# The residual add of the delta stage: VectorE adds x to the output projection, in place of identity matmuls and ScalarE's copy

### Which function is being tuned?

```
x = L0_attn_hidden_states
xn = _layernorm(x, axis=-1)
x = x + _L0_attn_ref(xn, ...) + _L0_ffn_ref(xn, ...)
...
# in _L0_attn_ref, after the delta rule over chunks of 32 tokens:
branches = jnp.stack([fir_s, fir_l, delta_out, v], axis=-2)
...
wts = jax.nn.softmax(logits, axis=-1)
o = jnp.einsum('blhc,blhcd->blhd', wts, branches)
o = o * jax.lax.rsqrt(jnp.mean(o * o, axis=-1, keepdims=True) + 1e-05) * o_norm_w
return o.reshape(b, l, h * dv) @ o_proj_w.T
```

### What does the change do?

TensorE no longer adds x by a second matmul (identity times x) that accumulates into the same PSUM; project is one product for each of the 4 token tiles, and it no longer waits for x. ScalarE no longer copies the sum from PSUM to xres. VectorE gets one tensor_tensor of 128 x 512 elements per sequence, which reads the PSUM and x in xres and writes xres in place; it waits for the projection and for x, and signals x1_ready, for which the store and apply(b) wait. In VectorE's list both of them stand behind the transposes channels_k (L909) of the next pair, where there is one, and ahead of states(14).

```diff
--- before.py
+++ after.py
@@ -786,10 +786,6 @@
                 pair_up(pair_w[b], psA[b][:, :, 0])
                 pair_up(pair_u[b], psA[b][:, :, 1]).then_inc(kept_act[b], 1)
 
-            def keep_out(i, b):
-                act.wait_ge(out_made[b], START + i + 1)
-                A.copy(xres[b][:].rearrange("p t (c d) -> p (t c) d", d=C), psA[b][:, :, 1]).then_inc(x1_ready[b], 1)
-
             def head_squares(i, b):
                 act.wait_ge(head_in[b], START + 32 * (i + 1))
                 if not isinstance(i, int) or i:
@@ -862,9 +858,6 @@
                     deviations(i - 2)
                 if more:
                     beta_exp(i + 1)
-                if out:
-                    for b in range(2):
-                        keep_out(i - 3, b)
                 if mixing:
                     exps(i - 2)
                 if levels:
@@ -940,6 +933,12 @@
                 V.tensor_tensor(imq[b][:, :, 0], mask(2), psA[b][:, :, 0], ALU.subtract)
                 V.tensor_tensor(imq[b][:, :, 1], cm[b][:, 2], psA[b][:, :, 1], ALU.subtract
                                 ).then_inc(kept_dve[b], 1)
+
+            def add_x(i, b):
+                dve.wait_ge(out_made[b], START + i + 1)
+                dve.wait_ge(x_in[b], START + 16 * (i + 1))
+                res = xres[b][:].rearrange("p t (c d) -> p (t c) d", d=C)
+                V.tensor_tensor(res, psA[b][:, :, 1], res, ALU.add).then_inc(x1_ready[b], 1)
 
             def keep_state(i, u):
 
@@ -1066,6 +1065,9 @@
                     betas(i + 1)
                     for b in range(2):
                         channels_k(i + 1, b)
+                if out:
+                    for b in range(2):
+                        add_x(i - 3, b)
                 states(14)
                 if mixing:
                     logits(i - 2)
@@ -1152,12 +1154,9 @@
             def project(i, b):
 
                 wait(mixT_ready[b], START + i + 1)
-                wait(x_in[b], START + 16 * (i + 1))
                 for t in range(TILES):
                     out = psA[b][:, TILES * t:TILES * (t + 1), 1]
-                    mm(out, mixT[b][:, bass.ts(t, P)], w_o[:], start=True, stop=False)
-                    ins = mm(out, ident[:], xres[b][:, t, :].rearrange("p (c d) -> p c d", d=C),
-                             start=False, stop=True)
+                    ins = mm(out, mixT[b][:, bass.ts(t, P)], w_o[:], start=True, stop=True)
                 ins.then_inc(out_made[b], 1)
 
             def apply(i, b, out):
```

### Where does the old version spend its time?

The page is one execution under the profiler, slowest core; times in us unless marked ns, Lnnn a source line. Parts: engine busy times, 40 slices in busy tenths (PEclk is TensorE's granted clock), DMA queues, the critical chain, the costliest instruction groups (busy, mean ns, idle before and its releaser), DMA issues. The chain is left out here.

```text
span 1851.7 us, 53089 instructions
## 1 busy us (share of the span) xinstructions
PE 1431.1 (77%) x21196; PEld 1219.1 (66%) x21196; DVE 1166.0 (63%) x2249; ACT 848.8 (46%) x1515; POOL 795.2 (43%) x779
## 2 busy tenths in 40 slices
PE   5767767487877878787379989973999999377775
PEld 2333346477777767777268879972888888366664
DVE  5778634345677767756547665433999997734332
ACT  4666635444444534534234444433767664222221
POOL 1221145553647547546301010007777760057776
PEclk9888889689788878779589999996999999689998
DMA  4443410342143242333266666663232320057664
GB/s 144 175 159 136 170 47 11 96 109 70 39 105 97 69 121 75 92 89 85 70 175 173 195 180 190 190 175 82 67 84 66 81 66 24 8 158 205 179 181 112
DMA packets 291530, 210.70 MB, mean 114 GB/s; under 512 B 90715, under 2 KB 257628, under 8 KB 287856
## 3 DMA queue, kind: packets, MB, share of 16 engines
q1 hardware_dynamic: 275280, 165.57, 31.4%
q0 software_dynamic: 16032, 41.98, 7.7%
HBM read 128.82 MB, written 67.11 MB: 106 GB/s over the span
## 5 line engine op out<-in xcount | busy, mean ns | idle before, releaser
L1127 PE MATMUL psA<-arows,pair_p 64*64 64x64 f32 (+1 forms) x5120 | 214.7, 250 | 26.9 <-issue 11.1
L1127 PEld LDWEIGHTS psA<-arows,pair_p 64*64 64x64 f32 x5120 | 204.5, 168 | 38.2 <-issue 35.3
L2315 POOL DMA_INDIRECT got<-scratch_rows,slot x128 | 172.7, 1349 | 37.6 <-issue 37.3
L1681 ACT ACTIVATE relu<-psEH 128x256 f32<-128x256 f32 x288 | 109.4, 383 | 157.8 <-PE psEH L1860 151.0
L1745 DVE TENSOR_TENSOR ehid<-relu 128x256 f32<-128x256 f32 x288 | 124.3, 467 | 66.7 <-ACT relu L1681 66.4
L771 ACT ACTIVATE pair_p<-powT,side 128x512 f32<-128x512 f32 x160 | 106.6, 714 | 116.8 <-DVE powT L933 99.0
L1868 PE MATMUL psY_l<-w_down,ehid 128*128 128x128 f32 x1152 | 143.8, 279 | 8.6 <-DVE ehid L1745 6.1
L1860 PE MATMUL psEH<-rows0T,w_up 128*128 128x256 f32 x576 | 140.2, 387 | 7.6 <-ACT rows0T L1677 4.8
L1868 PEld LDWEIGHTS psY_l<-w_down,ehid 128*128 128x128 f32 x1152 | 136.4, 194 | 11.6 <-DVE ehid L1745 6.5
L712 POOL DMA_INDIRECT scratch_slots<-xnr,slot x128 | 124.7, 974 | 37.0 <-issue 36.4
L1860 PEld LDWEIGHTS psEH<-rows0T,w_up 128*128 128x128 f32 x576 | 105.4, 193 | 22.4 <-ACT rows0T L1677 6.5
(11 more groups left out here) (294 smaller groups left out, 3481.2 us busy)
## 6 DMA issues: line engine op xcount, KB each, us to landing
w_up<-in_w_fc SPq DMA_DIRECT2D x72, 256.0 KB, 2.8
w_down<-in_w_down SPq DMA_DIRECT2D x72, 256.0 KB, 3.1
scratch_head<-head SPq DMA_DIRECT2D x16, 1024.0 KB, 3.9
head_t<-scratch_head SPq DMA_DIRECT2D x16, 768.0 KB, 4.9
scratch_slots<-zeros POOLq DMA_DIRECT2D x10, 1024.0 KB, 4.3
w_up_x<-in_w_fc SPq DMA_DIRECT2D x40, 256.0 KB, 3.6
w_down_x<-in_w_down SPq DMA_DIRECT2D x40, 256.0 KB
rows0s<-scratch_slots SPq DMA_DIRECT2D x72, 128.0 KB, 2.6
```

The costliest lines, as they stand in the source:

```text
L1127: ins = mm(psA[b][half(s), u, part], left[half(s), u].rearrange("p k d -> p (k d)"), right[half(s), u, part], start=True, stop=True)
L1681: A.activation(relu[b][:, m], psH[:, m], ACT.Relu).then_inc(relu_ready[b], 1)
L2315: pool.indirect_dma_start(out=got[k][n % 2][:, t, :], out_offset=None, in_=dram["rows0"][0:N0 * GS0, :], in_offset=bass.IndirectOffsetOnAx ...
```

### How long did it take before?

| what | number |
|---|---|
| span of the profiled execution | 1851.7 us (its own time 1854.06 us) |
| busy over the whole span | PE 77%, DVE 63%, ACT 46%, POOL 43% |
| window 576 to 911 us, which holds almost all of turns 3 to 8 (335 us) | PE 252.10, DVE 238.30, POOL 179.12, ACT 146.11 us busy |

### Faster or slower?

Run time went up by 0.75%.

The changed kernel takes 1859.38 us (median of 7 runs, 1852.18 to 1861.63); the kernel before, in its 7 runs beside them, 1842.2 us (1838.23 to 1849.53). The ratio is 1.0075, 95% interval [1.005, 1.0099]: slower by some 14 us (0.0075 x 1842), between 9 and 18. The profiled execution has a span of 1857.1 us against 1851.7 us. So the traces are read for where the time goes, and the timed runs for how much it is. Over the whole span PE is busy 76%, DVE 63%, ACT 45%, POOL 42%, so the shares hardly show anything. The turns do.

The account below looks back on a forecast made before the run. VectorE, waiting for GpSimd, was taken to bound turns 3 to 6, PE turns 7 and 8. +5.5 to +9 us, less 0.5 and 2, gave +3 to +6.5 on 1844.65; some vanishing in slack, 1848 us, range 1836 to 1857.

Parts of the forecast that it names:

- within 1%: Whole kernel: time changes by less than 1% either way, chance 0.89; faster by over 1% had 0.05, slower 0.06.
- The removed identity products, 11 to 18 us of TensorE, bring nothing in turns 3 to 6: Project block, 6 turns: 11 to 18 us of PE go, but in turns 3 to 6 VectorE is the late party.
- The adds push VectorE's chain back by 1.35 us in each of turns 3 to 6, +5.5 to +9 us: VectorE's list behind L909: two adds of about 0.69 us delay the chain, 4 x 1.4 to 2.2 us in all.
- Apply(0) has to wait for the first add, but that is mostly hidden behind the late exponential of the softmax: Turn 5: apply(0) at about 725.0 us instead of 722.54, mostly hidden behind ScalarE's late exponential.
- Turns 7 and 8 win 2.5 us: Turns without L909, VectorE waits for PE: shorter project less the adds gives about -0.5 us and -2 us.

### Why was the prediction wrong in size?

The forecast was 1848 us, +3.4 us, with a range of 1836 to 1857; the changed kernel took 1859.38 us beside 1842.2 us, a ratio of 1.0075 [1.005, 1.0099], some 14 us. The direction was right, and so was "within 1%", which had a chance of 0.89; but the size was too small by a factor of four, and the median lies above the range.

**The main cause.** The adds stand in VectorE's list behind two transposes (those of channels_k) that wait for GpSimd, and TensorE's apply (128 small products of another pair of sequences for each b), which overwrites the PSUM that the adds read, waits for them: 24.9 us of waiting in four turns, up to 8.5 us in one, where the kernel before had 1.7 us. Apply(0), which used to run beside that wait for GpSimd, now runs behind it, and the stretches of turns 3 to 6 from the second of these transposes to the next ones of VectorE's list (channels_q) grow from 53.0 to 64.2 us. In every kernel that was traced these stretches are short without that wait (50.9 us with the adds moved ahead of the transposes, 53.5 us with only the identity products taken out of the kernel before, 56.7 us with ScalarE freeing the PSUM) and long with it (63.8 us with a copy in place of the add, 61.8 us with extra products that keep TensorE busy in the wait). With the two adds moved ahead of the transposes and nothing else changed, the kernel took 1836.49 us beside 1839.98 us, ratio 0.998 [0.9954, 1.0006]: the loss is gone.

**The removed identity products, 11 to 18 us of TensorE, bring nothing in turns 3 to 6: right.** From the transpose to mixT to the second channels_k transpose these turns take 32.45 us before and after, although TensorE is busy 25.5 us on average in it before and 21.4 after; by the trace GpSimd's list sets it. With the products alone taken out of the kernel before (x left out) the time stayed, ratio 1.0009 [0.9986, 1.0031]; with them put back into the changed kernel and a plain copy on VectorE, 1.0071, as good as the 1.0075 without them.

**The adds push VectorE's chain back by 1.35 us in each of turns 3 to 6, +5.5 to +9 us: right in kind.** The two adds take 1.25 us. With ScalarE freeing the PSUM as before, so that apply didn't wait for the adds, and the adds left at their place, the kernel took 1846.36 us beside 1839.98 us, ratio 1.0039 [1.0019, 1.0058], about 7 us (0.0039 x 1840). That kernel has ScalarE's copies besides, so the 7 us are not the adds' place alone.

**Apply(0) has to wait for the first add, but that is mostly hidden behind the late exponential of the softmax: wrong, and this is the step that failed.** It left out about half of the loss, 0.0075 - 0.0039 of 1840 us, some 6.6 us (anything from 1 to 12 by the two intervals, an estimate). The later start itself was seen rightly for turn 5: against the second transpose apply(0) starts 2.6 us later than before. But it was looked up in that turn alone (in turn 4 it is 5.0 us), and two things behind it were overlooked. First, the exponential isn't the only thing behind apply(0): step 14 of the chain of state steps, apply(1) and step 15 follow it in TensorE's list, and in turn 5 VectorE, which had not waited for step 14 before, now waits 1.95 us for it. Second, nothing was put down for a longer apply(0). It took 1.99 us in each of the four turns before, and takes 3.3 to 3.6 us now, behind a standstill of 3.7 to 8.5 us; in turn 5 it ends 5.2 us behind the start of the second transpose, the exponential 4.1 us.

The granted clock in apply(0) was 1.00 in all four turns before (2.4 GHz) and is 0.58, 0.54, 0.50 and 0.50 now; 0.50 is the lower of its two levels, 1.2 GHz. In turns 5 and 6 it had been 1.00 in the work just ahead of the standstill, and had fallen by its end; in turns 3 and 4 it had been 0.50 ahead of it already. The Trainium skill, "TensorE: Matmul & The Clock Gate", section "The HAM clock gate", says that the throttled state is the default and that activity releases it; turns 5 and 6 agree, with 3.64 and 3.63 us for the 128 products behind the two longest standstills against 1.99 us.

**What stays open: what the clock itself costs.** 1.3 to 1.6 us more for apply(0) in four turns would make 5 to 6 us. But with 16 filler products that kept TensorE busy in the wait the ratio was 1.0088 [1.0059, 1.0118], no lower than without them; where the clock stayed up, apply(0) took 1.99 us, TensorE then stood still for 1.8 us without a releaser, and the stretch to the next channels_q was 2 us longer than in the turns where it did not. And with the adds moved ahead of the transposes the granted clock in these stretches was 0.62 to 0.86, about as low as in the changed kernel, and the loss was gone. So a low clock alone does not bring the loss. The filler raised the clock in two of four turns only, so whether the clock has a share in it stays open.

**Turns 7 and 8 win 2.5 us: right in sum.** They have no channels_k transposes, and took 76.7 us instead of 79.4 us in the two traces. The split was forecast as 0.5 and 2 us, and came out as 1.3 us in each.

### What carries over to other kernels?

A release that another engine waits for should not stand in a list behind something that waits for a third engine: before moving work to an engine, look at what the instruction ahead of the new place waits for, and place the work in a wait that exists already (here the wait of 2.39 us for beta). When a new wait is argued away as hidden, follow everything that stands behind the delayed instruction in its own engine's list, and allow for TensorE being slower behind a standstill (here 3.64 us for what had taken 1.99 us). And where a stretch has the same length to 0.05 us in every turn, look for the engine whose list fills it; here it was GpSimd's, and work taken from TensorE in that stretch brought nothing.

### What did the runs show of the hardware that was not expected?

- TensorE stands still in or behind bursts of 128 small products, without a releaser in the trace. In the kernel with the filler it was 1.76 and 1.85 us in step 14, right behind apply(0) at the full clock; in the changed kernel, with apply(0) at the low clock (3.3 to 3.6 us), there was none at that place in three turns of four and 0.44 us in the fourth. So with the filler the faster burst was paid back by the hole behind it. It is no rule: in the kernel before, at the full clock, the hole at that place was 1.49 us in turn 6 and none in turns 3 and 5. What TensorE waits for is not in the trace.
- With everything saved from TensorE and ScalarE and nothing lost (the adds placed early), the kernel is 0.2% below the one before, and the interval [0.9954, 1.0006] includes no change: 96 records of a matmul on the busiest engine had no price at this place that 10 runs can show.
